# A second place in memory for one weight block of the attention pairs, loaded one pair ahead

### What is the reference?

```python
xn = layernorm(x)                                # x: 4 x 2048 x 4096, float32
attn = einsum('bsi,oi->bso', xn, weight) + bias  # weight 4096 x 4096
gate = silu(einsum(xn, gate_w) * gate_s)         # gate_w, up_w 11008 x 4096, int32
up   = einsum(xn, up_w) * up_s
out  = x + attn + einsum(gate * up, down_w) * down_s
```

### What was edited?

For the attention units 88, 92, 96 and 100 the lower right block gets a place of its own (`q11c`, for the last `q11d`). Units 90, 94 and 98 keep the old one. Its load is issued ahead of the other loads of the pair and waits for a product one pair earlier than before. The place `q11c` overlaps the one that held quarter (0,1) of the first output tile; that quarter moves to another place, so its load waits for B7 and the next load into that place waits for its store.

```diff
+    q11c = area(15, 4)
+    q11d = area(191, 4)
@@ quad
         if u % 4 == 2 and u <= NGU and t == 1 and h == 1:
             return q11b[:, 0:n * 128]
+        if NGU < u <= UW and u % 4 == 0 and t == 1 and h == 1:
+            return (q11d if u == UW else q11c)[:, 0:n * 128]
@@ acb
-            k = (14, 8)[i] if q < 2 else (199, 201)[i]
+            k = 8 if q == 1 else (199, 201)[i]
@@ sync
             sy.wait_ge(s_mm, MM[GL, "D4"])
             a_load(0, 3)
+            a_load(0, 2)
+            sy.wait_ge(s_mm, MM[GL, "B7"])
             a_load(0, 1)
-            a_load(0, 2)
@@ sync, for m in range(NNP)
-                    a_stored(0, 1)
                     a_stored(1, 1)
@@
                 if m == 0:
-                    a_load(q + 2, 1)
                     a_load(q + 3, 1)
-                elif q + 2 < 2 * NNP:
+                if q + 2 < 2 * NNP:
                     a_stored(q, 1)
                     a_load(q + 2, 1)
@@ gpsimd
             for u in range(NGU + 2, UW + 2, 2):
+                g.wait_ge(s_mm, MM[GL, "B4"] if u == NGU + 2 else MM[GL, "D4"] if u == NGU + 4 else
+                          MM[UA - 2, "A6"] if u == UW else MM[u - 4, "D3"])
+                q_load(u, 1, 1)
                 g.wait_ge(s_mm, MM[u - 2, "P1"])
                 g.wait_ge(s_sum, SM[u - 2, "S2"])
                 g.wait_ge(s_sum, SM[u - 2, "S3"])
@@
                 q_load(u + 1, 0, 0)
-                g.wait_ge(s_mm, MM[u - 2, "D3"])
-                q_load(u, 1, 1)
                 g.wait_ge(s_mm, MM[u - 1, "P7"])
                 q_load(u + 1, 1, 0)
```

### What does the profiler show before the change?

One profiled execution on the slowest core, in us unless ns is written; L12 is line 12 of the kernel. 1 busy time (PEld: TensorE's weight loads), 2 busy tenths in 40 slices (PEclk: granted clock), 3 DMA queues, 4 the chain that ended last, 5 costly groups with the idle time before them and its releaser, 6 DMA issues.

```text
span 3499.8 us, 61912 instructions; the slowest of 8 cores (3447.3 to 3499.8 us)
## 1 busy us (share of the span) xinstructions
PE 3442.9 (98%) x20840; PEld 2046.0 (58%) x20840; DVE 2393.6 (68%) x3461; ACT 352.2 (10%) x628; POOL 293.2 (8%) x526
## 2 busy tenths in 40 slices
PE   6999999999999999999999999999999999999999
PEld 3566666666666666666666655554444444444444
DVE  7778888888888888888888875554544454445443
ACT  4111111111111111111111100000000000000000
POOL 1000000000000000000000000010000000000000
PEclk9889999999999999999999999999999999999999
DMA  9657777777777777777777687888899889987886
GB/s 168 123 107 128 133 132 128 126 127 127 127 132 130 127 127 127 128 129 133 132 127 125 127 164 171 192 186 203 174 205 201 169 181 209 215 183 158 188 186 145
DMA packets 198354, 533.59 MB, mean 152 GB/s; under 512 B 20896, under 2 KB 42912, under 8 KB 198048
## 3 DMA queue, kind: packets, MB, share of 16 engines
q0 software_dynamic: 87456, 313.56, 58.6%
q1 hardware_dynamic: 77184, 155.24, 13.8%
q10 hardware_dynamic: 33408, 60.83, 5.2%
HBM read 755.52 MB, written 86.51 MB: 241 GB/s over the span
## 4 chain that ended last, share of the span: by engine, by line
PE 95%; DMA 3%; issue 1%; DVE 0%; DVEq 0%; POOL 0%; ACT 0%; POOLq 0%; ACTq 0%
PE ps L791 34%; PE ps L797 32%; PE ps L786 29%; DMA mem<-wt 1%; DMA mem<-xq 1%; DMA mem<-gp 1%; DVE mem L1609 0%; DVE mem L1164 0%; DVE mem L1520 0%; DVE mem L1672 0%; DVE mem L1083 0%; POOL mem L644 0%; DVE mem L1722 0%; DVE mem L1471 0%; DVE mem L1677 0%
## 5 line engine op out<-in xcount | busy, mean ns | idle before, releaser
L791 PE MATMUL ps<-mem 128*128 128x512 f16 x5632 | 1292.1, 385 | 12.0 <-DVE mem L1083 5.7
L797 PE MATMUL ps<-mem 128*128 128x256 f16 x10136 | 1176.0, 274 | 16.0 <-DVE mem L1164 11.9
L797 PEld LDWEIGHTS ps<-mem 128*128 128x128 f16 x10136 | 994.0, 98 | 213.3 <-issue 31.8
L786 PE MATMUL ps<-mem 128*128 128x512 f16 x4816 | 1040.4, 379 | 0.8 <-DVE mem L1677 0.6
L791 PEld LDWEIGHTS ps<-mem 128*128 128x128 f16 x5632 | 557.1, 99 | 631.3 <-issue 78.9
L786 PEld LDWEIGHTS ps<-mem 128*128 128x128 f16 x4816 | 470.8, 98 | 570.2 <-issue 3.1
L1313 DVE TENSOR_TENSOR mem<-ps,mem 128x256 f32<-128x256 f32 x1008 | 407.8, 421 | 281.2 <-PE ps L797 226.1
L1672 DVE SCALAR_TENSOR_TENSOR mem<-ps,scl_sb,mem 128x512 f32<-128x512 f32 x144 | 108.0, 750 | 164.6 <-PE ps L786 163.3
L1083 DVE TENSOR_TENSOR mem<-mem 128x2048 f16<-128x2048 f16 (+2 forms) x150 | 177.6, 1184 | 50.3 <-DMA mem<-wt 31.4
L651 POOL DMA_DIRECT2D mem<-up x172 | 91.0, 529 | 1363.5 <-PE ps L797 1129.0
L1260 DVE TENSOR_TENSOR mem<-mem 128x2048 f16<-128x2048 f16 x168 | 204.3, 1216 | 0.0
(11 more groups left out here) (59 smaller groups left out, 996.9 us busy)
## 6 DMA issues: line engine op xcount, KB each, us to landing
mem<-gp POOLq DMA_DIRECT2D x172, 512.0 KB, 10.0
mem<-up POOLq DMA_DIRECT2D x172, 512.0 KB, 8.5
mem<-dw POOLq DMA_DIRECT2D x64, 896.0 KB, 11.3
mem<-xst SPq DMA_DIRECT2D x86, 512.0 KB, 6.3
yac<-mem ACTq DMA_DIRECT2D x168, 256.0 KB, 8.0
mem<-yac SPq DMA_DIRECT2D x168, 256.0 KB, 8.7
mem<-wt POOLq DMA_DIRECT2D x64, 512.0 KB, 9.2
mem<-dw POOLq DMA_DIRECT2D x32, 960.0 KB, 12.3
```

The costliest lines, as they stand in the source:

```text
L786: i = t.matmul(out, lhs(k), hg(c, f, k, 1), start=(start and k == 0), stop=(k == n - 1), skip_group_check=True)
L791: i = t.matmul(out3, lhs(k), xk(f, k), start=(start and k == 0), stop=(k == n - 1), skip_group_check=True)
L797: i = t.matmul(out[:, 0:256], w[:, o + k * 128:o + (k + 1) * 128], x(k), start=(start and k == 0), stop=(k == 7), skip_group_check=True)
```

### How long did it take before?

| what | value |
|---|---|
| time, median of 3 (lowest to highest) | 3800.34 us (3475.13 to 3801.59) |
| profiled execution, its own time | 3501.37 us |
| its span, slowest core (5) | 3499.8 us |
| core 4: span, clock, TensorE waits for L1164 in 2003 to 2410 us | 3477.0 us, 0.990, 3.7 us |
| core 5: span, clock, the same waits | 3499.8 us, 0.987, 11.9 us |
| core 3: span, clock, the same waits | 3447.3 us, 0.999, 3.2 us |
| TensorE busy, VectorE busy (core 5) | 98%, 68% |
| `wt` load: size, median us to landing | 512 KB, 9.2 us |

### What happened to the run time?

Run time went down by 0.62%.

| | before | after |
|---|---|---|
| median of 5 (lowest to highest) | 3475.13 us (3472.78 to 3801.59) | 3451.18 us (3450.52 to 3793.36) |
| ratio of the comparable runs, 95% interval | | 0.9938 (0.9919 to 0.9958) |
| profiled execution, its own time | 3501.37 us | 3450.52 us |
| spans of the eight cores | 3447.3 to 3499.8 us | 3445.1 to 3449.0 us |
| spread of the spans | 52.5 us | 3.9 us |

The kernel is 0.6% faster, by about 22 to 24 us (the first between the medians of the comparable times, the second between the medians of five). The highest times of both kernels, and some in every experiment, all but one where the load is issued at P7, come from executions in which a die had a lower clock; such times are left out of every comparison.

What follows compares the result with a forecast made beforehand. TensorE, nearly always busy in the pairs, was taken as the bound; at most about 27 us removable on the slowest core, floor about 3475 us. From 3475 (profiled-like run) and 3463 (fastest-like) it forecast 3468 us, range 3448 to 3488.

Steps and rivals of the forecast that it cites:

- The main cause, and the mechanism: End of each attention pair: A6 waits for a VectorE subtraction queued behind a load-bound weight sum; 5.49 us of TensorE idle.
- Where the lead comes from: In the pair: the sum then depends on the lower left block, released by P7 about 9.5 us before D3.
- The waits in the pairs and in front of the last stage go: Attention pairs and last stage: nearly all of 11.9 us and most of 5.2 us of TensorE waits should go.
- The slowest core's time can fall to about 3475 us and not further: Whole kernel: core 4, with only 3.7 us of these waits, ran 3477.0 us; nothing is gained outside the pairs.
- 3463 us for a run like the fastest: Whole kernel: time forecast for a run like the fastest undisturbed one before the change, which took 3475.13 us.
- The clock's part, about 10 us on the slowest core: Behind the stops: granted clock 0.91 over 40 us and 0.94 over 60 us, losing 3.6 us each; some 3 us elsewhere.
- "I count nothing" for the first tile's quarter: First output tile: quarter loaded after B7, about 9.5 us later, but its eviction has roughly 12 us; no cost counted.
- The rival, that the early load crowds the upper right blocks: Pair's head, fourth weight sums: each of seven pairs stops another 5.5 us, about 3515 us; no separate chance given.

### Why was the prediction right in its mechanism and its range, and too small in its size?

The measured time, 3451.18 us, lies in the forecast range (3448 to 3488), but the forecast itself, 3468 us, promised 7 us of gain where 24 were measured. The range's lower end was only 3 us below the result, and nothing in the prediction works it out, so that the range held is in part luck. The kernel is faster because TensorE no longer stops at the end of a pair; the total price of those stops was nearly right (27 us for the slowest core), and what went wrong is the time it was subtracted from.

- **The main cause, and the mechanism: right.** The forecast said that TensorE stops because the small weight sum As2 stands in VectorE's order behind the next pair's first weight sum, and that sum waits for a load which can be issued only after D3 (the last product that reads the old block). Measured: with the second place kept and only the issue put back behind D3 the kernel took 3468.64 to 3473.67 us (0.9995 of the kernel before, 0.9982 to 1.0008); so the gain is the earlier issue, to within that interval. And with the load as late as before but VectorE's sum moved behind As2 and As4 it took 3454.45 to 3456.60 us (0.9953); and no stop for As2 was left on any core; so in the pairs the late load hurts through what queues behind it.
- **Where the lead comes from: right.** The forecast counted 9.5 us between P7, which frees the lower left block, and D3, against a stop of 5.5 us. With the load issued at P7 of the same pair, about 10 us ahead of D3, the one comparable time was 3450.93 us and no stop for As2 was left.
- **The waits in the pairs and in front of the last stage go: right.** Core 5 waited 11.9 us for As2 and 5.2 us for the last stage's addition; after the change 2.4 us of another wait are left, for an addition that TensorE waited for on no core before. With only the last load late, a stop of 3.4 to 4.4 us came back on some cores and the kernel took 3454.11 to 3454.67 us.
- **The slowest core's time can fall to about 3475 us and not further: wrong.** This floor was read from core 4, which had few of these waits (3.7 us) and still a span of 3477.0 us. But core 4, as cores 0, 1 and 5, had lost its time at the start of that one execution, in code that the change does not touch. The stretch of 0 to 300 us, core 4 before and core 4 after:

```profile
0.00:300.00 300.00, 269.36 (x1560) 161.70 (x1561) 220.89 (x281) 69.44 (x87) 31.04 (x62) 0.89 0.77 134
```

```profile
0.00:300.00 300.00, 266.68 (x1754) 170.51 (x1755) 241.16 (x316) 74.28 (x96) 34.73 (x69) 0.99 0.84 144
```

  TensorE is busy as long in both, at a granted clock of 0.89 and 0.99, and runs 1560 matmuls in one and 1754 in the other; 0.10 of 300 us is 30 us. Core 3, which had neither that loss nor many waits (3.2 us), had a span of 3447.3 us already before the change: it showed the true floor, and every core now lies within 2.2 us of it (3445.1 to 3449.0). The same start was in the 3501.37 us from which the forecast took its 27 us of waits and clock to reach 3475. Taken from the undisturbed 3475.13 us instead, the same sum gives 3448 us, 3 us below the result.
- **3463 us for a run like the fastest, 12 us below 3475.13: the mis-sized term.** It is no more than one wait's total, 11.9 us. The cores that set the time lose more. With the load late again, core 2 waited 17.1 us and core 5 13.7 us in all, and behind two of core 2's stops the granted clock fell, which stretched the next two products by 1.5 us each time. For core 2 that is 20.1 us, of which the changed kernel keeps 1.9 us of waits: 18.2 us, beside a measured difference of its spans of 16.7 us (3465.3 and 3448.6). The clock had been counted for the profiled execution and left out for the fast one.
- **The clock's part, about 10 us on the slowest core: too large.** It was read as 0.91 over 40 us, 0.94 over 60 us and some 3 us more. Such a mean also counts the stop itself, whose length was already in the sum. On core 5 the granted clock was 0.50 over 2098 to 2100 us, while TensorE still stood idle. What the fall cost is the extra time of the products behind the stop:

```profile
2093.89 1.04 PE L797 MATMUL ps<-mem 128*128 128x256 f16 x8
2100.42 1.86 PE L797 MATMUL ps<-mem 128*128 128x256 f16 x8 [5.49 <-DVE mem L1164]
2102.08 4.95 PE L791 MATMUL ps<-mem 128*128 128x512 f16 x16
...
2108.62 3.62 PE L791 MATMUL ps<-mem 128*128 128x512 f16 x16
```

  That is 0.8 and 1.3 us, 2.2 us instead of 3.6. Behind the other three stops of core 5 that a slower stretch followed it was 1.7, 1.7 and 1.9 us, so 7.5 us in all. The excess was partly offset, as another wait of 1.5 us had been left out of the sum.
- **"I count nothing" for the first tile's quarter, loaded about 9.5 us later: right.** VectorE waited 0.20 us for an output tile load at 2044 us on core 5, TensorE not at all.
- **The rival, that the early load crowds the upper right blocks: half seen, without a price.** The weight loads of core 5 landed after 10.7 us (median) instead of 9.2 us, and VectorE's wait in front of the fourth weight sums (L1116) grew from 6.1 to 21.6 us. Core 5 is the extreme case: over the eight cores these waits were 6.1 to 17.3 us before and 16.8 to 23.1 us after. The waits of core 5, kernel after:

```profile
DVE mem L1116 <- DMA mem<-wt: 21.6, 6, 4.6
DVE mem L1470 <- DMA mem<-xf: 10.7, 3, 8.0
```

  None of the 21.6 us reached TensorE, as VectorE has slack there. The second row did reach it: an output tile load held VectorE for 8.02 us before 2370 us, and the 2.4 us stop at 2373 us follows. Such a stop, of 0.6 to 2.4 us, stands on four cores of the changed kernel and on none of the kernel before. What delays that load was not tried.

### What carries over to other kernels?

When an engine stops for a cheap operation, look at what stands in front of that operation in its queue: if it is one that waits for a load, moving it back a few places (3455.9 us here, median of the five comparable runs) can win most of what more memory and an earlier load win (3451 us). A second place need not give much lead: against stops of up to 6 us, ten microseconds served as well as a whole pair ahead (46.76 us) in the one comparable time; less was not tried. Before a span is taken for a floor or for the base of a sum, compare the granted clock of all cores in stretches that the change does not touch: with another start, core 4 had 3477 us where core 3 had 3447 us. And when a stop's length is already counted, take the clock's price from the work behind it and not from a mean over a stretch that holds the stop.

### What did the runs show of the hardware?

**Neighbouring cores did not share the loss.** Of cores 0 and 1, 2 and 3, 4 and 5, 6 and 7, one was slow and the other not, as long as the load was late: in the eleven comparable executions of the kernel before, the two differed by 8 us or more in 43 of 44 cases. In three executions of the kernel before, the spans were (us):

```
3450.1 3464.5 | 3471.2 3448.4 | 3448.8 3465.1 | 3465.5 3448.4
3454.4 3467.7 | 3464.8 3449.7 | 3466.4 3450.1 | 3451.4 3471.9
3468.2 3449.7 | 3467.0 3449.1 | 3449.0 3466.1 | 3450.3 3466.0
```

Which of the two is slow changes from run to run. With the load early the two differ by at most 5.0 us in the comparable executions, and in the profiled one all cores lie at 3445 to 3449 us. By the Trainium skill, HBM Reference, section Specifications (TRN2), two cores share one part of the memory and its bandwidth; that the cores fall into these pairs agrees with it, but no run here let one core of a pair work alone, so why one wins and the other loses stays open. The time is that of the slowest core, and with one slow core in each pair every run had the loss.

**What a short stop costs beyond itself: nothing, or 1.5 to 2.6 us.** Behind every stop of 5.4 to 6.2 us, in the kernel before and in the one with the load late again, the next two products took 1.5 to 2.6 us longer than at full clock (1.04 and 3.62 us). Behind stops of up to 1.9 us they took no longer. In between the length does not decide: stops of 1.97 to 2.94 us were followed by a loss of 1.5 to 1.7 us in some cases and by none in others. The stops of 3.4 to 5.3 us in front of the last stage cost 1.7 to 1.9 us more than their length. Two of almost the same length, first core 5 of the kernel before, then core 3 with the load late again:

```profile
2203.35 1.50 PE L797 MATMUL ps<-mem 128*128 128x256 f16 x8 [2.35 <-DVE mem L1164]
2204.65 4.87 PE L791 MATMUL ps<-mem 128*128 128x512 f16 x16
```

```profile
2067.80 1.03 PE L800 MATMUL ps<-mem 128*128 128x256 f16 x8 [2.47 <-DVE mem L1167]
2068.68 3.62 PE L794 MATMUL ps<-mem 128*128 128x512 f16 x16
```

After stops of 5.49 us (kernel before, core 5) and 5.75 us the granted clock was 0.50 and 0.52 over the next 3 us; after one of 1.87 us it was 1.00. The stretches of core 5, kernel before, ahead of and behind the stop:

```profile
2088.00:2094.00 6.00, 6.00 (x41) 3.85 (x40) 1.78 (x3) 0.00 (x0) 1.06 (x2) 1.00 1.02 158
...
2100.00:2103.00 3.00, 2.58 (x11) 1.52 (x12) 2.56 (x7) 0.00 (x0) 0.00 (x0) 0.50 1.05 247
2103.00:2106.00 3.00, 3.00 (x11) 1.16 (x10) 1.02 (x1) 0.00 (x0) 0.00 (x0) 0.70 1.04 300
2106.00:2112.00 6.00, 6.00 (x37) 3.51 (x36) 2.73 (x4) 0.00 (x0) 0.53 (x1) 1.00 0.82 181
```
